# Shifted-window attention: the output's chunks projected one pair of windows later

## The edit

A chunk is projected one step later. Before, parts 0, 1 and 2 of a row came in the third and fourth pair of the next row and the first pair of the one after it; now they come in the fourth, the first and the second. The chunk of remainders, once in 16 rows, moves from the second to the third pair, which holds no other chunk. The list of steps grows by one, and GpSimd waits once, behind the loop, for the residuals so far.

```diff
-STEPS = PAIRS * ROWS + 6
+STEPS = PAIRS * ROWS + 7
...
     row, p = divmod(t, PAIRS)
-    row, part = {2: (row - 1, 0), 3: (row - 1, 1), 0: (row - 2, 2), 1: (row - 2, CHUNKS)}[p]
+    row, part = {3: (row - 1, 0), 0: (row - 2, 1), 1: (row - 2, 2), 2: (row - 2, CHUNKS)}[p]
...
                 image(m)
+            pool.wait_ge(s_xb, chunks_before(8 * (LAST + 1) + BIAS_AHEAD))
             split_probabilities(8 * (LAST + 1) - 1, 8 * (LAST + 1))
```

## The program it belongs to

```python
B, H, W, C = 16, 56, 56, 384              # WS = 7, HEADS = 12, HEAD_DIM = 32, DISP = 3
x = x + attention(group_norm(x, G=32))

def attention(x, w_qkv, pos_emb, w_out, b_out):
    x = jnp.roll(x, shift=(-DISP, -DISP), axis=(1, 2))
    q, k, v = jnp.split(x @ w_qkv.T, 3, axis=-1)
    q, k, v = (win(q), win(k), win(v))    # (B, HEADS, 64 windows, 49, 32)
    dots = jnp.einsum('bhwid,bhwjd->bhwij', q, k) * scale
    dots = dots + pos_emb[rel[:, :, 0], rel[:, :, 1]] + mask
    attn = jax.nn.softmax(dots, axis=-1)
    out = unwin(jnp.einsum('bhwij,bhwjd->bhwid', attn, v))
    return jnp.roll(out @ w_out.T + b_out, shift=(DISP, DISP), axis=(1, 2))
```

## Where the time went without the edit

| | |
|---|---|
| time, median of 3 runs (lowest to highest) | 4250.94 us (4249.82 to 4251.36) |
| profiled execution, its span | 4250.67 us, 4248.9 us |
| busy: TensorE, VectorE, ScalarE, GpSimd | 3998.8, 3676.0, 2313.5, 2102.1 us |
| fourth pair, 1999.75 to 2006.49 us: TensorE, VectorE busy | 6.70, 6.44 of 6.74 us |
| first pair, 2006.49 to 2015.16 us | 8.65, 7.05 of 8.67 us |
| second pair, 2015.16 to 2024.05 us | 7.88, 7.29 of 8.89 us |
| third pair, 2024.05 to 2031.26 us | 7.21, 6.74 of 7.21 us |

### Profiler output for the unedited kernel

One profiled execution on the slowest core, in us unless ns is written; L12 is line 12 of the kernel. 1 busy time (PEld: TensorE's weight loads), 2 busy tenths in 40 slices (PEclk: granted clock), 3 DMA queues, 4 the chain that ended last, 5 costly groups with the idle time before them and its releaser, 6 DMA issues.

```text
span 4248.9 us, 163876 instructions
## 1 busy us (share of the span) xinstructions
PE 3998.8 (94%) x64304; PEld 2757.0 (65%) x64304; DVE 3676.0 (87%) x9291; ACT 2313.5 (54%) x4609; POOL 2102.1 (49%) x1813
## 2 busy tenths in 40 slices
PE   3999999999999999999999999999999999999998
PEld 1666666666666666666666666666666666666665
DVE  6888888888888888888888888888888888888886
ACT  0555555555555555555555555555555555555554
POOL 1445545544554545554455455545545455554554
PEclk9999999999999999999999999999999999999998
DMA  4445455454544554554454554545555545544542
GB/s 125 121 130 144 125 135 143 126 135 131 135 134 132 133 136 128 133 142 122 130 147 125 133 139 128 138 132 132 133 132 137 136 126 135 137 127 130 135 112 80
DMA packets 288056, 555.95 MB, mean 131 GB/s; under 512 B 45793, under 2 KB 197858, under 8 KB 279906
## 3 DMA queue, kind: packets, MB, share of 16 engines
q1 hardware_dynamic: 287298, 545.46, 48.5%
HBM read 237.00 MB, written 77.07 MB: 74 GB/s over the span
## 4 chain that ended last, share of the span: by engine, by line
PE 81%; DVE 9%; ACT 6%; issue 2%; SPq 1%; DMA 0%; POOL 0%; DVEq 0%; ACTq 0%; POOLq 0%
PE ps_pj L1205 23%; PE ps_pj L1201 16%; PE ps_post L1310 14%; PE ps_post L1292 5%; ACT ph L775 4%; PE ps_st L1269 4%; PE ps_sa L1239 3%; PE ps_st L1239 3%; PE ps_pv L1285 3%; PE ps_pv L1284 3%; PE ps_pv L1283 3%; PE ps_pj L1189 2%; ACT qk L686 2%; DVE qk L973 1%; DVE mx L1024 1%
## 5 line engine op out<-in xcount | busy, mean ns | idle before, releaser
L653 POOL TENSOR_TENSOR rb<-tq,cst 128x588 bf16<-128x588 bf16 x512 | 606.4, 1184 | 1851.7 <-ACT tq L762 1851.7
L686 ACT ACTIVATE qk<-ps_pj 128x392 f16<-128x392 f32 x768 | 382.0, 497 | 922.0 <-PE ps_pj L1205 915.8
L1205 PE MATMUL ps_pj<-xh,wh 128*128 128x392 f16 x2304 | 766.9, 333 | 116.5 <-DVE qk L973 105.3
L973 DVE TENSOR_TENSOR qk<-ps_pj,qk 128x392 f16<-128x392 f32 x768 | 434.0, 565 | 395.1 <-ACT qk L686 382.7
L775 ACT ACTIVATE ph<-ps_st,sc 64x588 f16<-64x588 f32 x1024 | 772.2, 754 | 6.4
L1205 PE MATMUL ps_pj<-xh,wl 128*128 128x392 f16 x2304 | 765.3, 332 | 0.0
L1205 PE MATMUL ps_pj<-xl,wh 128*128 128x392 f16 x2304 | 765.1, 332 | 0.0
L639 POOL TENSOR_TENSOR pl<-pf,ph 64x588 f16<-64x588 f32 x512 | 650.4, 1270 | 152.0 <-POOL rb L653 147.5
L1069 DVE TENSOR_TENSOR pl<-pf,ph 64x588 f16<-64x588 f32 x512 | 547.9, 1070 | 1.0 <-ACT ph L775 0.9
L1283 PE MATMUL ps_pv<-vh,ph 128*128 128x33 f16 x6144 | 516.6, 177 | 0.2 <-DVE pl L1069 0.2
L1285 PE MATMUL ps_pv<-vh,pl 128*128 128x33 f16 x6144 | 515.6, 177 | 0.0
(11 more groups left out here) (115 smaller groups left out, 8536.2 us busy)
## 6 DMA issues: line engine op xcount, KB each, us to landing
stack<-qk SPq DMA_DIRECT2D x1536, 147.0 KB
sx<-in_x SPq DMA_DIRECT2D x66, 1176.0 KB, 8.1
xb<-in_x SPq DMA_DIRECT2D x368, 192.0 KB
out<-xb SPq DMA_DIRECT2D x368, 192.0 KB
xs<-in_x SPq DMA_DIRECT2D x384, 84.0 KB
xs<-in_x SPq DMA_DIRECT2D x384, 63.0 KB
xs<-in_x SPq DMA_DIRECT2D x128, 66.0 KB
xs<-in_x SPq DMA_DIRECT2D x128, 49.5 KB
```

The lines of the kernel that those rows point to most:

```text
L653: nc.gpsimd.tensor_tensor(rb[:, :, :, :], tq[:, :, :].unsqueeze(2).broadcast_to([128, 2, HH, N]), const_of("own_head").unsqueeze(1).unsque ...
L686: nc.scalar.activation(qk[:, K_HIGH if kind == "k" else Q_HIGH, i, :], ps_pj[bank][:, 0:RT], ACT.Copy).then_inc(s_hi, 1)
L973: nc.vector.tensor_tensor(qk[:, lp, i, :], ps_pj[bank][:, 0:RT], qk[:, hp, i, :], ALU.subtract).then_inc(s_pjr, 1)
L1205: m = mm(ps_pj[bank][:, 0:RT].rearrange("p (w n) -> p w n", w=NW), wa[:, c, o:o + 128], xa[:, b, c, :, 0:N], **on)
```

## Forecast, written ahead of the run

TensorE was taken as the limit almost everywhere, with VectorE full through the third pair. Gaining 0.2 to 0.4 us per row over 128 rows gives 25 to 50 us, less about 2 for the tail: 4214 us, range 4165 to 4246.

## Timing with the edit

The edit cost 0.52% of the run time.

The changed kernel takes 4272.66 us (median of 5 runs, 4271.09 to 4274.71) against 4250.86 us for the kernel before in the same runs: 1.0052 times as long, 95% interval 1.0040 to 1.0064. It is 22 us slower. The profiled execution took 4271.09 us, its span 4269.3 us; over the whole span TensorE's granted clock was 0.996 of full speed in both profiles.

A forecast was written before the change was run, and what follows sets the result against it.

The forecast's parts named there:

- Filling TensorE's wait in the second pair: Second pair, before the last key projection: the moved chunk fills the 105.3 us wait, pushing that projection 0.33 us later.
- TensorE alone 1.1 us shorter per row: Whole row, counting TensorE only: about 1.1 us shorter, some 125 us over 112 rows; most not expected to arrive.
- A new wait for the shift columns takes up most of it: Fourth pair: logits come only 0.2 us earlier, TensorE ready 1.1 us earlier; waiting leaves 0.2 to 0.4 us gained per row.
- the term for VectorE: Third pair to fourth pair's logits: VectorE has no idle time; its only relief is the output operation, 0.52 us.
- the side that the prediction gave 0.15 and priced at 42 us: Slower case, chance 0.15: second pair's 0.33 us stays, its output operation cancels VectorE's third-pair relief; 42 us more, 4293 us.

## Afterwards

### Why the prediction was wrong

The forecast was 4214 us, faster; measured were 4272.66 us, slower by 22.

**The main cause.** The work that was taken off VectorE in the third pair was not what held it there: GpSimd was. Two of VectorE's operations that read two SBUF tensors, the subtraction that makes the low part of the probabilities and the small multiplication that sorts the maxima by window, end at a fixed distance (0.62 and 0.04 us in most rows) behind the GpSimd operation that runs beside them. So they grew as VectorE came earlier (means 1.163 to 1.525 us and 0.374 to 0.568 us), the shift columns that TensorE needs in the fourth pair came no earlier, and what the change had cost in the second pair remained. With GpSimd's addition of the bias moved out of that stretch and nothing else of the arithmetic changed, the changed kernel took 4223.44 us; the kernel before, with the addition moved out of that stretch too, took 4247.92 us. So with the addition out of the way the change is worth 24 us, and with it there it costs 22.

A smaller part, about 5 us by an estimate, is TensorE's clock. In 3 of the 15 rows in which VectorE finishes an image's statistics TensorE's granted clock was 0.89 to 0.90 from the third pair's logits to the next first pair's, at the lower of its two levels for part of it, after a standstill of 1.24 to 1.73 us; the stretch took 16.28 us in these and 14.56 us in the other twelve, which stood still as long with the clock at 1.00. In the kernel before, TensorE stood still for at most 0.83 us in those rows and the clock was 1.00 in all of them.

The Trainium skill, "SBUF — State Buffer", section "Who interferes with whom", says that a VectorE instruction with two SBUF inputs contends with a GpSimd instruction that reads SBUF; its section "Summary: rules for kernel authors" adds that the second one to issue is blocked until the first has finished. The trace agrees that the second is held: in 109 rows before and 121 after, the multiplication overlapped GpSimd's addition, and from the tenth to the ninetieth percentile it ended 0.04 us behind it. But 0.04 us is less than the 0.18 us that the multiplication takes alone, so the rows do not show that all of it waits. By that rule the relief of 0.52 us in front of the subtraction is worth little wherever GpSimd's subtraction is still running; measured, the subtraction took back 0.36 us of it on average.

The trace of the kernel before already showed the hold. VectorE's subtraction took 0.76 us in the first pair, where GpSimd ran nothing beside it, and 1.29 us in the third, where GpSimd's own subtraction ran until 2031.14 us; the multiplication of the fourth pair took 0.38 us and ended 0.04 us behind GpSimd's addition.

```profile
2015.01 0.76 DVE L1069 TENSOR_TENSOR pl<-pf,ph 64x588 f16<-64x588 f32 x1
2029.87 1.27 POOL L639 TENSOR_TENSOR pl<-pf,ph 64x588 f16<-64x588 f32 x1 [0.29 <-POOL rb L653]
2034.00 0.38 DVE L1030 TENSOR_TENSOR mw<-mx,cst 128x24 f32<-128x24 f32 x1
2033.35 0.99 POOL L627 TENSOR_TENSOR xb<-xb,bout 128x384 f32<-128x384 f32 x1
```

**Filling TensorE's wait in the second pair: right.** The prediction had the chunk fill the wait of 105.3 us and push the last key projection back by 0.33 us. The wait fell to 2.8 us, and the second pair became 0.285 us longer. One reading in it was off: the x transposes end at 2021.07 us by their row, not near 2020.95. The sum came out near all the same, as the chunk entered 0.34 us behind the start of the transposes and did not wait for their recorded end.

**TensorE alone 1.1 us shorter per row: nearly.** The first three pairs together became 0.84 us shorter (0.098 and 1.026 less, 0.285 more); the third lost less than the chunk's 1.46 us, in part because a projection of v now waits for the low part of the one before it (23.3 us in all).

**A new wait for the shift columns takes up most of it: right in kind, too small in size.** The prediction named this wait. It left 0.2 to 0.4 us of gain per row; the wait took more than all. In the fourth pair it grew from 8.4 to 97.3 us over 124 rows, 0.72 us per row, and the wait for the attended pair's low part behind it from 3.1 to 20.4 us, 0.14 us per row. The fourth pair became 1.000 us longer.

**The step that failed** is the term for VectorE: that it runs without idle time from the third pair to the fourth, so that taking out the output operation brings everything behind it 0.52 us earlier. VectorE showed no idle time, but part of what counted as busy was waiting. In the third pair the subtraction took back 0.36 us of the 0.52 on average, and in the fourth the multiplication 0.19 us more. An extra operation of 0.54 us put back in that place cost 10 us in all instead of the 68 us of its own length: in three rows of four the stretch from the third pair's logits to the next first pair's took 14.01 us before, 14.00 after and 14.00 with the extra work.

**The sum that came instead.** By the starts of VectorE's logits, a row changed by -0.09 + 0.295 - 0.295 + 0.25 = +0.16 us; over 124 rows that is 20 us. This is the side that the prediction gave 0.15 and priced at 42 us: the second pair's lengthening stays and nothing comes back. It came at half that size and for another reason: the prediction had VectorE's own work, moved from the third pair to the second, cancel the gain, and what cancelled it was GpSimd.

**What stays open.** With the addition moved, the changed kernel's TensorE still waits 71.9 us for the shift columns, 23.4 for the low part of v and 22.9 for that of the attended pair. Part of this is the subtraction, which is still held (1.560 us); with GpSimd's own subtraction cut to one head in that pair, which also brings GpSimd's later operations forward, the time fell to 4212.57 us. There VectorE waits more for ScalarE's high part of v, and TensorE's clock fell in 13 rows. How the remainder is shared between these was not measured, nor was the fall of the clock tested by itself.

### What to carry to other kernels

An operation that GpSimd holds up shows as a longer operation and not as idle time, so a VectorE that looks full may be waiting: compare the durations of the same operation at its different places in the loop, and where one is longer, look what GpSimd runs at that moment and whether their ends coincide. Work in front of such an operation cost nothing here in three rows of four, and taking it away gained nothing until GpSimd's addition was moved. Before a piece of work is shifted into another engine's wait, ask of the place that it leaves what ends last there once it is gone.

### What the runs showed of the hardware

The durations of three operations in the changed kernel, each 512 times (minimum, median and maximum in ns, then first and last start): GpSimd's subtraction, VectorE's multiplication, and the reduction to maxima, which has one input.

```profile
L639 POOL TENSOR_TENSOR pl<-pf,ph x512: 1263/1268/1908, 122.4 to 4247.6; 64x588 f16<-64x588 f32 x171
```

```profile
L1031 DVE TENSOR_TENSOR mw<-mx,cst x512: 166/183/658, 112.2 to 4238.9; 128x24 f32<-128x24 f32 x171
```

```profile
L1025 DVE TENSOR_REDUCE mx<-lg x512: 765/766/769, 111.4 to 4238.1; 128x12 f32<-128x588 f32 x171
```

Even an operation of 24 numbers per partition is held, for up to 0.48 us more than its 0.18, while the reduction of 588 numbers just in front of it, which also runs beside GpSimd, never differs by more than 4 ns. It works both ways: GpSimd's subtraction lasts up to 1.91 us for 1.27. It took 1.6 us or more 23 times, and each time VectorE's subtraction had begun before it or at most 0.02 us behind it, and took its 0.75 to 0.77 us. VectorE's subtraction, when held, ended 0.62 us behind GpSimd's recorded end, which is less than the 0.76 us that it takes alone; so either some of it passes before it is held, or GpSimd's recorded end is late, and the rows don't tell which.
